# Eight-core transformer block: v projected behind the first stacks, warming matmuls at the start left out

## Chip, cores, metric

The kernel runs on all 8 cores of one Trainium2 chip, two dies of four cores. Each core works for itself: nothing is exchanged. The metric is device microseconds of the slowest core.

## What is computed

The input is x of 4 sequences of 1024 tokens with 128 features. A layer of attention with 16 heads of 8 features, then a mixture of experts (2 shared and 8 routed ones, the best 2 of the routed ones weighted for every token, hidden size 512):

```
x = x + attention(_layernorm(x), ...)     # own layernorm inside, then:
    q = (xn @ Wq + bq); k = (xn @ Wk + bk); v = (xn @ Wv + bv)    # 16 heads of 8
    w = softmax(q k^T / sqrt(8));  y = w v
x = x + experts(_layernorm(x), ...)       # u + shared + gated routed experts, gelu, hidden 512
```

## The kernel before

A core owns 512 tokens (queries) of one sequence and reads all 1024 tokens of it (keys). Every engine has its own program, written out by hand in five functions, and the engines meet only at semaphores; within an engine the order of the code is the order of the work.

The part that the change touches is the first fifth, before and at the start of the attention loop:

- SyncE loads x in two halves, the constants (`given`, with the weights wq, wk, wv) and the weights of the experts.
- VectorE and ScalarE normalize the first half of x (`ln_stats` to `ln_apply`), TensorE turns it (`turn_x`, L1133) into a slot of PSUM, VectorE scales it into `xnT` (`ln_weights`, L809). TensorE projects q and the first half of k (`project`, L1139), then v of that half (`project_v`, L1145). The second half follows, with the second half of k (`project(2)`).
- q and k are each split into three bf16 parts, so that bf16 matmuls keep the precision: `part0` (L657) and `part1` (L662) on ScalarE, `remainder` (L831) and `part2` (L837) on VectorE; `part2(1)` sets the second count of `parts_ready`. For the second half of k, POOL takes the last part (L514, `second_ready`).
- `build(n)` (L1177, three bf16 matmuls of 512 columns) picks the parts of a pair of heads into a stack; nine stacks are built for the first three pairs, in the order BUILD_ORDER, into the banks BUILD_BANKS. ScalarE copies each (`keep_build`, L679 and L681), except the first keys, which VectorE copies (L852). The copy has to be done before the bank is written again.
- `scores(s)` (L1201) writes step s of 64 into one of two slots of PSUM; `maxima(s)` on VectorE (L859) reduces it to row maxima, and gives the slot back. Four steps make a unit (a pair of heads for 256 queries). After step 3 `whole_max` (L864) gives the maxima of unit 0, POOL splits them, `rows_of_max` (L1261, L1264) puts them beside the stacks, `set_bias` (L691) copies that, and only then may `shifted(0, 0)` (L1229) make the shifted scores that ScalarE exponentiates (L724).
- From there TensorE's loop over steps s issues in a row: `shifted` of step s, `scores` of step s + 8, and `weigh` (L1249, probabilities times v, from step 5). Its first five steps hold two warming matmuls each (`keep_warm`, L1122, on a tile of zeros) in the place of `weigh`.
- v leaves PSUM by `take_v` on VectorE (L842), one half after maxima(1), one after maxima(3). Bank 5 is handed from v to build(4), which waits for it.

TensorE runs warming matmuls too before the first turn (14), after both turns (2 each) and before the first build (2). In the text below S is the start of maxima(0).

Of the kernel before, what the change touches and what calls it, by code (L numbers as in the profile page):

```python
# [25 lines left out]
ACT = mybir.ActivationFunctionType  # L26
AX = mybir.AxisListType

P = 128
CORES = 8  # L30
B, T, D = 4, 1024, 128
H, DH = 16, 8
# [50 lines left out]
BUILT = 3  # L83
# [2 lines left out]


BUILD_ORDER = ((0, 0), (0, 1), (1, 0), (0, 2), (1, 1), (1, 2), (2, 0), (2, 1), (2, 2))
BUILD_BANKS = (7, 3, 7, 4, 5, 7, 4, 5, 7)
FIRST_KEYS = BUILD_ORDER.index((0, 1))  # L90

BUILD_BEHIND = {1: 2, 2: 1, 3: 2, 4: 1, 5: 1}
# [4 lines left out]
TWO_ONES = struct.unpack("f", struct.pack("I", 0x3F803F80))[0]  # L97


WARM_FIRST, WARM_TURNED, WARM_STACKS, WARM_STEP = 14, 2, 2, 2  # L100

E_SHARED, E_ROUTED, TOPK = 2, 8, 2
EXPERTS = E_SHARED + E_ROUTED
# [67 lines left out]
def kept(j):  # L171

    return j + 1 - (j > FIRST_KEYS)
# [29 lines left out]
def transformer_block(nc, x, consts, picks, w1, w2, out):  # L203
    with ExitStack() as ctx:
# [103 lines left out]
        gates_place = (exp_ring[(exp_item(CHUNKS * UNITS - 1) + 1) % EXP_BANKS], misc)  # L308

        build_bank = lambda j: bank[BUILD_BANKS[j]]  # L310
        up_ps, y_ps = bank[0:4], bank[4:7]
        out_ps = (misc, bank[0], bank[1])

# [312 lines left out]
        def _(act):  # L626
# [32 lines left out]
            def part1(n):  # L659
                act.wait_ge(rest_done, n + 1)  # L660
                dst = q_parts[:, 1, :] if n == 0 else k_parts[:, 1, (n - 1) * HALF:n * HALF]
                nc.scalar.copy(dst, rest[:, n, :]).then_inc(part1_done, 1)  # L662
# [3 lines left out]
            ln_apply(1)  # L666
            part0(1)
            part1(0)
            part1(1)
            A(loaded[:, 1:2], zeros[:, 0:1], ACT.Exp)  # L670
            part0(2)

            def keep_build(n):
# [86 lines left out]
        def _(dve):  # L760
# [44 lines left out]
            def ln_weights(i):  # L805

                dve.wait_ge(consts_in, 16)
                dve.wait_ge(xt_full, i + 1)
                V.tensor_scalar(xnT[:, i * HALF:(i + 1) * HALF], bank[i][:, :], column("ln_g"), column("ln_b"), ALU.mult, ALU.add  # L809
                                ).then_inc(xnT_ready, 1)  # L810
# [17 lines left out]
            def remainder(n):  # L828
                dve.wait_ge(part0_done, n + 1)
                src = q_parts[:, 0, :] if n == 0 else k_parts[:, 0, (n - 1) * HALF:n * HALF]  # L830
                V.scalar_tensor_tensor(rest[:, n, :], bank[2 + n][:, :], column("bq" if n == 0 else "bk"), src,  # L831
                                       ALU.add, ALU.subtract).then_inc(rest_done, 1)
# [6 lines left out]
            def take_v(i):  # L839
                dve.wait_ge(v_full, i + 1)  # L840
                shape = [P, TILES // 2, H, DH]
                V.tensor_tensor(vst[:, 4 * i:4 * i + 4, :, 0:DH], bank[5 + i][:, :].rearrange("p (t h d) -> p t h d", h=H, d=DH),  # L842
                                matrix("bv").rearrange("p (h d) -> p h d", d=DH).unsqueeze(1).to_broadcast(shape),
                                ALU.add).then_inc(v_ready, 1)

            remainder(0)
            remainder(1)
            ln_weights(1)
            part2(0)
            part2(1)  # L850
            remainder(2)
# [158 lines left out]

            for s in range(STEPS * UNITS):
                maxima(s)
                if s == 1:
                    take_v(0)
                if s % STEPS == STEPS - 1:
                    whole_max(s // STEPS)
                if s == STEPS - 1:
                    take_v(1)
                if s == O_AT:
                    normalise(0)  # L1020
                if 0 <= s - O_AT - 1 < FIRST_NORMS // 2:
                    for part in range(2 * (s - O_AT - 1), 2 * (s - O_AT)):
                        norms2(0, part)
                elif s == LAST_STEP - 2:
                    norms2(0, NORM_PARTS - 2)
# [91 lines left out]
        def _(pe):  # L1117
# [4 lines left out]
                    mm(place[:, :], cold[:, 0:P], cold[:, :], start=True, stop=True)  # L1122


            pe.wait_ge(cold_set, 1)
            keep_warm(WARM_FIRST)
            pe.wait_ge(ident_ready, 2)

            def turn_x(i):
# [12 lines left out]
            def project_v(i):  # L1142
                for t in range(4):
                    at = (4 * i + t) * P
                    last = mm(bank[5 + i][:, t * P:(t + 1) * P], xnT[:, at:at + P], matrix("wv"), start=True, stop=True)  # L1145
                last.then_inc(v_full, 1)

            turn_x(0)
            keep_warm(WARM_TURNED)
            pe.wait_ge(consts_in, 16)  # L1150
            pe.wait_ge(xnT_ready, 1)
            project(0)
            project(1)
            project_v(0)
            turn_x(1)
            keep_warm(WARM_TURNED)
            pe.wait_ge(xnT_ready, 2)
            project(2)
            project_v(1)

            def build(n):

                p, i = BUILD_ORDER[n]
                if n == 0:
                    pe.wait_ge(pick_ready, 1)
                if n < FIRST_KEYS + 1:
                    pe.wait_ge(parts_ready, i + 1)
                elif (p, i) == (0, 2):
                    pe.wait_ge(second_ready, 1)
                before = [j for j in range(n) if BUILD_BANKS[j] == BUILD_BANKS[n]]  # L1170
                if before:
                    pe.wait_ge(built, kept(before[-1]))
                elif BUILD_BANKS[n] == 5:
                    pe.wait_ge(v_ready, 1)
                for part in range(PARTS):
                    src = q_parts[:, part, :] if i == 0 else k_parts[:, part, (i - 1) * HALF:i * HALF]
                    last = mm(build_bank(n), pick[:, p, min(i, 1), part, :], src,  # L1177
                              start=(part == 0), stop=(part == PARTS - 1))
                last.then_inc(build_full, 1)

            keep_warm(WARM_STACKS, bank[1])
            for n in range(FIRST_KEYS + 1):
                build(n)


            def scores(s):
# [132 lines left out]
            for s in range(LEAD - 1):  # L1319
                scores(s)  # L1320
                for _ in range(BUILD_BEHIND.get(s, 0)):
                    build(n)
                    n += 1
            pe.wait_ge(v_ready, 2)
            rows_of_max(0)

            pe.wait_ge(built, kept(BUILT * BUILDS - 1))
            for u in range(UNITS):
                for d in range(STEPS):
                    s = STEPS * u + d  # L1330
                    shifted(u, d)
                    if s == 0:
                        scores(LEAD - 1)
                    if s + LEAD <= LAST_STEP:
                        scores(s + LEAD)
                    if d == ROWS_AT and u < UNITS - 1:
                        rows_of_max(u + 1)
                    if s == LAST_STEP:
                        up(0)
                        turn_gates(0)  # L1340
                    else:
                        for i in range(weighed(s), weighed(s + 1)):
                            weigh(*divmod(i, TILES))
                    if s < WEIGH_AT:
                        keep_warm(WARM_STEP, o_ps)
                    if s in TURN_STEPS:
                        turn_o(TURN_STEPS.index(s))
                    elif s == ROWS_STEP:
                        turn_rows(0)
                    elif s == SCORES_STEP:  # L1350
                        route_rows(0)
# [104 lines left out]
```

## Time and profile before

| | us |
|---|---|
| runs | 183.48 and 196.9, median 190.19 |
| the profiled execution, its time | 183.41 |
| its span on the slowest core (core 3) | 181.6 |
| spans of the eight cores | 179.7 to 181.6 |
| TensorE matmuls busy, core 3 | 167.3 (92%) |
| VectorE / ScalarE / POOL busy | 151.3 / 142.4 / 88.1 |

The time is that of the whole execution; the span goes from a core's first instruction to its last, and 1.8 us lie around it. The two runs lie 13.4 us apart; the profiled execution is beside the lower one, and all sums below are made against it. The profile shown is core 3's, unless a row says otherwise. The profile's TensorE durations reach from issue to the last result, so neighbours overlap; the distance from one start to the next is the rate. The granted clock of a stretch is given as a share of 2.4 GHz.

### The profile page before, as it was taken

What the parts mean: (1) busy time and instruction counts of PE and PEld (TensorE: products, weight loads), DVE (VectorE), ACT (ScalarE), POOL (GpSimd) and SP (SyncE); (2) the same over time, 40 slices, a digit from 0 to 9 for tenths busy, and PEclk for the clock granted to TensorE, in tenths of its full rate; (3) what the DMA queues carried; (4) which work ended last, traced back from release to release, by engine and by line L of the source; (5) the groups of instructions that cost most, each with busy time, mean ns of one, the idle gap of its engine ahead of it and who ended that gap; (6) DMA issues with size and microseconds to landing.
All of it is one profiled execution on the core that took longest, in us unless ns stands there. A gap on an engine that the chain in (4) does not pass through costs nothing.

```text
span 181.6 us, 4299 instructions; the slowest of 8 cores (179.7 to 181.6 us)
## 1 busy us (share of the span) xinstructions
PE 167.3 (92%) x1475; PEld 96.9 (53%) x1475; DVE 151.3 (83%) x289; ACT 142.4 (78%) x308; POOL 88.1 (49%) x192
## 2 busy tenths in 40 slices
PE   5887598999999999999899989999999999999991
PEld 2354132333333333343233344699998888889980
DVE  6767799999999999989999617289987996598993
ACT  4556546999999999969899984999759798958850
POOL 7400523877888888883446885011054320065420
PEclk9999999999999999999999996999999999999999
DMA  6794252337980000000000000043000004500011
GB/s 129 185 294 132 86 148 70 95 101 202 296 262 3 4 0 0 4 0 5 0 0 5 0 4 2 0 117 119 0 4 2 0 0 114 125 0 0 4 31 31
DMA packets 8958, 11.67 MB, mean 64 GB/s; under 512 B 712, under 2 KB 5288, under 8 KB 8936
## 3 DMA queue, kind: packets, MB, share of 16 engines
q1 hardware_dynamic: 8936, 11.39, 22.6%
q8 instruction: 12, 0.20, 0.5%
q14 instruction: 10, 0.08, 0.1%
HBM read 9.63 MB, written 1.75 MB: 63 GB/s over the span
## 4 chain that ended last, share of the span: by engine, by line
PE 63%; DVE 15%; ACT 8%; issue 6%; DMA 4%; POOL 1%; SPq 1%; POOLq 0%; DVEq 0%; ACTq 0%
PE bank L1249 17%; PE bank L1229 9%; PE slot L1201 5%; DVE halfmax L859 5%; ACT probs L724 5%; PE slot L1308 4%; PE bank L1365 4%; DMA given<-consts 4%; PE slot L1316 4%; PE slot L1315 4%; PE bank L1368 3%; PE bank L1367 3%; DVE hid_low L1037 2%; PE bank L1261 2%; PE slot L1277 1%
## 5 line engine op out<-in xcount | busy, mean ns | idle before, releaser
L724 ACT ACTIVATE probs<-bank 128x512 f32<-128x512 f32 x128 | 69.7, 599 | 10.2 <-PE bank L1229 6.6
L859 DVE TENSOR_REDUCE halfmax<-slot 128x2 f32<-128x1024 f32 x64 | 75.1, 1219 | 2.3 <-PE slot L1201 1.9
L1037 DVE TENSOR_TENSOR hid_low<-hid,hid_high 128x256 fp32r<-128x256 f32 (+1 forms) x68 | 37.0, 568 | 10.2 <-ACT hid_high L748 9.4
L1249 PE MATMUL bank<-probs,vst 128*32 128x256 f32 x512 | 40.3, 397 | 1.1 <-ACT o_sb L698 1.0
L743 ACT ACTIVATE hid<-slot,given 128x256 f32<-128x256 f32 (+1 forms) x68 | 32.0, 513 | 6.0 <-PE slot L1316 6.0
L1229 PE MATMUL bank<-qs,ks 64*128 64x256 bf16 x256 | 27.4, 275 | 1.2 <-ACT qs L691 0.6
L1201 PE MATMUL slot<-ks,qs 64*128 64x512 bf16 x128 | 25.3, 378 | 2.8 <-DVE halfmax L859 1.7
L611 POOL TENSOR_TENSOR acc<-acc,gated 128x256 f32<-128x256 f32 (+1 forms) x11 | 11.0, 1003 | 28.4 <-DVE gated L1061 28.4
L748 ACT CAST hid_high<-hid 128x256 fp32r<-128x256 f32 (+1 forms) x55 | 23.4, 459 | 0.0
L1229 PEld LDWEIGHTS bank<-qs,ks 64*128 64x128 bf16 x256 | 8.7, 94 | 27.3 <-ACT probs L724 19.0
L1365 PE MATMUL bank<-hid_high,w_high 128*128 128x256 f32 (+1 forms) x68 | 21.2, 311 | 0.6 <-DVE hid_low L1037 0.6
L1308 PE MATMUL slot<-rT_high,w_high 128*128 128x256 f32 (+1 forms) x68 | 21.1, 310 | 0.0
L1368 PE MATMUL bank<-hid_high,w_low 128*128 128x256 f32 (+1 forms) x68 | 20.5, 301 | 0.0
L1367 PE MATMUL bank<-hid_low,w_high 128*128 128x256 f32 (+1 forms) x68 | 20.5, 301 | 0.0
L1316 PE MATMUL slot<-rT_high,w_low 128*128 128x256 f32 (+1 forms) x68 | 20.5, 301 | 0.0
L1315 PE MATMUL slot<-rT_low,w_high 128*128 128x256 f32 (+1 forms) x68 | 20.4, 301 | 0.0
L1249 PEld LDWEIGHTS bank<-probs,vst 128*32 128x32 f32 x512 | 11.1, 109 | 17.2 <-ACT probs L724 9.0
L617 POOL TENSOR_SCALAR hid_high<-hid 128x256 fp32r<-128x256 f32 x13 | 6.6, 509 | 17.7 <-ACT hid L743 17.6
L1365 PEld LDWEIGHTS bank<-hid_high,w_high 128*128 128x128 f32 x68 | 12.8, 189 | 1.8 <-DVE hid_low L1037 1.2
L1308 PEld LDWEIGHTS slot<-rT_high,w_high 128*128 128x128 f32 x68 | 12.8, 189 | 1.5 <-ACT hid L743 0.7
L547 POOL TENSOR_TENSOR w_low<-w_raw,w_high 128x512 fp32r<-128x512 f32 x10 | 12.7, 1271 | 1.2
L543 POOL TENSOR_TENSOR w_low<-w_raw,w_high 128x512 fp32r<-128x512 f32 x10 | 12.7, 1270 | 1.2
(169 smaller groups left out, 242.9 us busy)
## 6 DMA issues: line engine op xcount, KB each, us to landing
w_raw<-w SPq DMA_DIRECT2D x20, 256.0 KB, 6.9
gate_in<-gates_scr SPq DMA_DIRECT2D x2, 640.0 KB, 5.6
ks<-k_scr SPq DMA_DIRECT2D x10, 96.0 KB
gate_in<-gates_scr SPq DMA_DIRECT2D x2, 384.0 KB, 5.0
x_res<-x SPq DMA_DIRECT2D x2, 256.0 KB, 3.2
k_scr<-k_parts SPq DMA_DIRECT2D x1, 480.0 KB, 3.5
qs<-q_scr SPq DMA_DIRECT2D x10, 48.0 KB
k_scr<-k_parts SPq DMA_DIRECT2D x1, 320.0 KB, 4.2
```

The lines of the kernel that those rows point to most:

```text
L724: held(A(probs[:, u % PROBS_RING, 2 * d + a, :], exp_bank(m), ACT.Exp, scale=SCALE), s2_full, m + 1).then_inc(exp_done, 1)
L743: held(A(hid[:, n % 2, k, 0:size], up_ps[k][:, 0:size], ACT.Gelu, bias=column("b1", e * HCH + k)), up_full, HCH * n + k + 1).then_inc(gelu ...
L859: held(V.tensor_reduce(halfmax[:, u % 2, :, tile, half], max_slot[max_item(s) % SLOTS][:, :, :], AX.X, ALU.max), s1_full, 2 * (s + 1)).the ...
L1037: ins = V.tensor_tensor(hid_low[:, n % 2, k, 0:size], hid[:, n % 2, k, 0:size], hid_high[:, n % 2, k, 0:size].bitcast(F32), ALU.subtract)
L1201: ins = mm(max_slot[max_item(s) % SLOTS][:, a, :], qs[rows, p, at:at + P], ks[rows, p, half * HALF:(half + 1) * HALF], start=True, stop=True)
L1229: ins = mm(exp_bank(m)[:, i * QUERIES:(i + 1) * QUERIES], ks[rows, p, c * P:(c + 1) * P], qs[rows, p, g * QUERIES:(g + 1) * QUERIES], star ...
L1249: last = mm(o_ps[VCOLS * h:VCOLS * (h + 1), 0:QUERIES], vst[:, c, head, :], probs[:, u % PROBS_RING, c // 2 * 2 + a, at], start=(c == 0), ...
L1308: ins = mm(up_ps[k][:, 0:size], high, rT_high[:, cs], start=True, stop=False)
L1315: mm(up_ps[k][:, 0:size], high, rT_low[:, cs], start=False, stop=False)
L1316: mm(up_ps[k][:, 0:size], low, rT_high[:, cs], start=False, stop=True).then_inc(up_full, 1)
L1365: held(mm(result, high, hid_high[:, n % 2, k, 0:size], start=(k == 0), stop=False), low_done, HCH * n + k + 1)
L1367: mm(result, high, hid_low[:, n % 2, k, 0:size], start=False, stop=False)
```

## The change

`project_v(0)` moves behind the first two builds, `project_v(1)` behind shifted(0, 0) of step 0, where it writes bank 7 instead of bank 6. `take_v(0)` moves behind maxima(3), `take_v(1)` behind maxima(6). Builds use banks 7 and 4 in turn. VectorE turns the second half (`ln_weights(1)`) ahead of `remainder(1)`; ScalarE issues the load of the Exp table ahead of `part1(1)`. The 20 warming matmuls outside the attention loop go, and those of its steps 0 to 2; steps 3 and 4 keep theirs.

```diff
-BUILD_BANKS = (7, 3, 7, 4, 5, 7, 4, 5, 7)
+BUILD_BANKS = (7, 3, 7, 4, 7, 4, 7, 4, 7)
-WARM_FIRST, WARM_TURNED, WARM_STACKS, WARM_STEP = 14, 2, 2, 2
+WARM_STEP = 2
+WARM_FROM = 3
+        v_bank = (bank[5], bank[7])
...
             part1(0)
+            A(loaded[:, 1:2], zeros[:, 0:1], ACT.Exp)
             part1(1)
-            A(loaded[:, 1:2], zeros[:, 0:1], ACT.Exp)
...
             remainder(0)
+            ln_weights(1)
             remainder(1)
-            ln_weights(1)
...
                 maxima(s)
-                if s == 1:
-                    take_v(0)
                 if s % STEPS == STEPS - 1:
                     whole_max(s // STEPS)
                 if s == STEPS - 1:
+                    take_v(0)
+                elif s == STEPS + 2:
                     take_v(1)
...
-            pe.wait_ge(cold_set, 1)
-            keep_warm(WARM_FIRST)
             pe.wait_ge(ident_ready, 2)
...
             turn_x(0)
-            keep_warm(WARM_TURNED)
             pe.wait_ge(consts_in, 16)
             pe.wait_ge(xnT_ready, 1)
             project(0)
             project(1)
-            project_v(0)
             turn_x(1)
-            keep_warm(WARM_TURNED)
             pe.wait_ge(xnT_ready, 2)
             project(2)
-            project_v(1)
...
-            keep_warm(WARM_STACKS, bank[1])
             for n in range(FIRST_KEYS + 1):
                 build(n)
+            project_v(0)
...
                     shifted(u, d)
                     if s == 0:
+                        pe.wait_ge(built, kept(BUILT * BUILDS - 1))
+                        project_v(1)
                         scores(LEAD - 1)
...
-                    if s < WEIGH_AT:
+                    if WARM_FROM <= s < WEIGH_AT:
```

TensorE's program from its start to the first scores, before (L1122 the warming matmuls, L1133 `turn_x`, L1139 `project`, L1145 `project_v`, L1177 `build`, L1201 `scores`; a row's x is its number of matmuls):

```order
L1122 MATMUL bank<-cold 128x512 x14
L1133 MATMUL slot<-ident,xn 128x128 x4
L1122 MATMUL bank<-cold 128x512 x2
L1139 MATMUL slot<-xnT,given 128x512 x2
L1145 MATMUL bank<-given,xnT 128x128 x4
L1133 MATMUL slot<-ident,xn 128x128 x4
L1122 MATMUL bank<-cold 128x512 x2
L1139 MATMUL bank<-xnT,given 128x512
L1145 MATMUL bank<-given,xnT 128x128 x4
L1122 MATMUL slot<-cold 128x512 x2
L1177 MATMUL bank<-q_parts,pick 128x512 x3
L1177 MATMUL slot<-k_parts,pick 128x512 x3
```

and with the change (the same operations at L1134, L1140, L1172, L1146 and L1196):

```order
L1134 MATMUL slot<-ident,xn 128x128 x4
L1140 MATMUL slot<-xnT,given 128x512 x2
L1134 MATMUL slot<-ident,xn 128x128 x4
L1140 MATMUL bank<-xnT,given 128x512
L1172 MATMUL bank<-q_parts,pick 128x512 x3
L1172 MATMUL slot<-k_parts,pick 128x512 x3
L1146 MATMUL bank<-given,xnT 128x128 x4
L1196 MATMUL slot<-ks,qs 128x512 x4
```

The first half's v has gone from between the first k and the second turn to between build(1) and the first scores. The second half's v, on the same engine, stands at the entry of the attention loop (L1224 `shifted`):

```order
L1224 MATMUL bank<-qs,ks 128x256 x4
L1146 MATMUL bank<-given,xnT 128x128 x4
L1196 MATMUL slot<-ks,qs 128x512 x4
L1224 MATMUL bank<-qs,ks 128x256 x4
L1196 MATMUL slot<-ks,qs 128x512 x2
```

It now stands behind the first shifted scores and ahead of scores(7), where nothing stood before.

VectorE from `remainder(0)` to the maxima of unit 1, before (L831 `remainder`, L809 `ln_weights`, L859 `maxima`, L842 `take_v`):

```order
L831 SCALAR_TENSOR_TENSOR rest<-slot,given,q_parts 128x512
L831 SCALAR_TENSOR_TENSOR rest<-slot,given,k_parts 128x512
L809 TENSOR_SCALAR xnT<-slot,given 128x512
L837 TENSOR_TENSOR q_parts<-rest,q_parts 128x512
L837 TENSOR_TENSOR k_parts<-rest,k_parts 128x512
L831 SCALAR_TENSOR_TENSOR rest<-bank,given,k_parts 128x512
L852 TENSOR_SCALAR ks<-slot,given 128x512
L859 TENSOR_REDUCE halfmax<-slot 128x2 x2
L842 TENSOR_TENSOR vst<-bank,given 128x64x8
L859 TENSOR_REDUCE halfmax<-slot 128x2 x2
L864 TENSOR_REDUCE negmax<-halfmax 128x4
L842 TENSOR_TENSOR vst<-bank,given 128x64x8
```

and with the change, from the second `ln_weights`:

```order
L812 TENSOR_SCALAR xnT<-slot,given 128x512
L834 SCALAR_TENSOR_TENSOR rest<-slot,given,k_parts 128x512
L840 TENSOR_TENSOR q_parts<-rest,q_parts 128x512
L840 TENSOR_TENSOR k_parts<-rest,k_parts 128x512
L834 SCALAR_TENSOR_TENSOR rest<-bank,given,k_parts 128x512
L855 TENSOR_SCALAR ks<-slot,given 128x512
L862 TENSOR_REDUCE halfmax<-slot 128x2 x4
L867 TENSOR_REDUCE negmax<-halfmax 128x4
L845 TENSOR_TENSOR vst<-bank,given 128x64x8
L862 TENSOR_REDUCE halfmax<-slot 128x2 x3
L845 TENSOR_TENSOR vst<-bank,given 128x64x8
L862 TENSOR_REDUCE halfmax<-slot 128x2
```

The same instructions; the two transfers of v now stand behind the fourth and the seventh maxima instead of behind the second and the fourth.

## Rows read from the trace of the kernel before

**Rows 1.** Spans and granted clock of the cores.

```profile
core 0: 179.7 us, clock 0.996
...
core 3: 181.6 us, clock 0.989
...
core 6: 181.2 us, clock 0.989
```

**Rows 2.** Timelines: start, length, engine, line, what; cores 0, 2, then 3.

```profile
1.86 5.96 PE L1122 MATMUL bank<-cold 128*128 128x512 bf16 x14 [1.86 <-DVE cold L763]
...
1.86 4.61 PE L1122 MATMUL bank<-cold 128*128 128x512 bf16 x14 [1.86 <-DVE cold L763]
...
8.66 0.59 PE L1122 MATMUL bank<-cold 128*128 128x512 bf16 x2
```

**Rows 3.** Timeline of f32 weighing, and a stretch: length, busy, granted clock, DMA, GB/s.

```profile
103.65 0.61 PE L1249 MATMUL bank<-probs,vst 128*32 128x256 f32 x8
...
109.36 1.08 PE L1249 MATMUL bank<-probs,vst 128*32 128x256 f32 x8
...
110.00:112.00 2.00, 2.00 (x18) 0.50 0.00 0
```

**Rows 4.** Timeline, 8 to 20 us: from the first turn to the first scores.

```profile
8.20 0.63 PE L1133 MATMUL slot<-ident,xn 128*128 128x128 f32 x4 [0.67 <-DVE xn L802]
...
9.13 0.81 DVE L809 TENSOR_SCALAR xnT<-slot,given 128x512 f32<-128x512 f32 x1 [0.40 <-DMA given<-consts]
...
10.08 1.96 PE L1139 MATMUL slot<-xnT,given 128*128 128x512 f32 x4 [0.83 <-DVE xnT L809]
...
11.28 0.69 ACT L657 ACTIVATE q_parts<-slot,given 128x512 bf16<-128x512 f32 x1 [0.48 <-PE slot L1139]
...
11.87 0.87 ACT L645 ACTIVATE xn<-x_res,small 128x128 f32<-128x128 f32 x2
11.88 1.05 PE L1145 MATMUL bank<-given,xnT 128*128 128x128 f32 x8
...
14.09 0.80 DVE L809 TENSOR_SCALAR xnT<-slot,given 128x512 f32<-128x512 f32 x1
14.26 0.62 ACT L662 CAST k_parts<-rest 128x512 bf16<-128x512 f32 x1 [0.45 <-DVE rest L831]
...
14.90 1.28 ACT L670 ACT_TABLE_LOAD   x1
...
15.41 0.69 DVE L837 TENSOR_TENSOR k_parts<-rest,k_parts 128x512 bf16<-128x512 f32 x1
...
17.94 0.81 PE L1177 MATMUL slot<-k_parts,pick 128*128 128x512 bf16 x3
...
18.79 0.75 DVE L852 TENSOR_SCALAR ks<-slot,given 128x512 bf16<-128x512 f32 x1 [0.96 <-PE slot L1177]
```

**Rows 5.** Timeline, 20 to 32 us: the maxima and what stands between them.

```profile
20.24 2.36 DVE L859 TENSOR_REDUCE halfmax<-slot 128x2 f32<-128x1024 f32 x2 [0.70 <-PE slot L1201]
...
22.51 0.68 DVE L842 TENSOR_TENSOR vst<-bank,given 128x512 f32<-128x512 f32 x1
...
22.73 0.39 PE L1201 MATMUL slot<-ks,qs 64*128 64x512 bf16 x2 [0.93 <-DVE halfmax L859]
...
23.18 2.58 DVE L859 TENSOR_REDUCE halfmax<-slot 128x2 f32<-128x1024 f32 x2
...
25.80 0.16 DVE L864 TENSOR_REDUCE negmax<-halfmax 128x4 f32<-128x8 f32 x1
...
25.88 0.69 DVE L842 TENSOR_TENSOR vst<-bank,given 128x512 f32<-128x512 f32 x1
...
29.22 0.40 PE L1229 MATMUL bank<-qs,ks 64*128 64x256 bf16 x4 [0.55 <-ACT qs L691]
...
31.23 1.22 DVE L859 TENSOR_REDUCE halfmax<-slot 128x2 f32<-128x1024 f32 x1
```

**Rows 6.** Timeline, at 37 us: scores(14) waits for a maximum.

```profile
37.22 0.10 PEld L1201 LDWEIGHTS slot<-ks,qs 64*128 64x128 bf16 x2 [0.24 <-DVE halfmax L859]
```

More of the change, by code:

```diff
@@ L841, in take_v @@
                 shape = [P, TILES // 2, H, DH]
-                V.tensor_tensor(vst[:, 4 * i:4 * i + 4, :, 0:DH], bank[5 + i][:, :].rearrange("p (t h d) -> p t h d", h=H, d=DH),
+                V.tensor_tensor(vst[:, 4 * i:4 * i + 4, :, 0:DH], v_bank[i][:, :].rearrange("p (t h d) -> p t h d", h=H, d=DH),
                                 matrix("bv").rearrange("p (h d) -> p h d", d=DH).unsqueeze(1).to_broadcast(shape),
@@ L1144, in project_v @@
                     at = (4 * i + t) * P
-                    last = mm(bank[5 + i][:, t * P:(t + 1) * P], xnT[:, at:at + P], matrix("wv"), start=True, stop=True)
+                    last = mm(v_bank[i][:, t * P:(t + 1) * P], xnT[:, at:at + P], matrix("wv"), start=True, stop=True)
                 last.then_inc(v_full, 1)
             turn_x(0)
-            keep_warm(WARM_TURNED)
             pe.wait_ge(consts_in, 16)
@@ L1172, in build @@
                     pe.wait_ge(built, kept(before[-1]))
-                elif BUILD_BANKS[n] == 5:
-                    pe.wait_ge(v_ready, 1)
                 for part in range(PARTS):
@@ L1323, in _ @@
                     n += 1
-            pe.wait_ge(v_ready, 2)
             rows_of_max(0)
-            pe.wait_ge(built, kept(BUILT * BUILDS - 1))
+            pe.wait_ge(v_ready, 1)
             for u in range(UNITS):
@@ L1343, in _ @@
                             weigh(*divmod(i, TILES))
-                    if s < WEIGH_AT:
+                    if WARM_FROM <= s < WEIGH_AT:
+                        if s == WARM_FROM:
+                            pe.wait_ge(cold_set, 1)
+                            pe.wait_ge(v_ready, 2)
                         keep_warm(WARM_STEP, o_ps)
```

## Prediction

> **What bounds the kernel now.** I read four views: the spans of the cores, the timeline of the first 32 us, the timeline around 37 and 109 us, and the stretches with their granted clock.
>
> First, the cores. Core 0 spans 179.7 us, the slowest, core 3, 181.6 us, and core 6 has 181.2 us; those two have a granted clock of 0.989, core 0 one of 0.996 [rows 1]. On core 3 the clock reads 0.50 from 110 to 112 us, and eight records of f32 weighing take 1.08 us there instead of 0.61 us just before [rows 3]. So the clock's lower level, 1.2 GHz, doubles f32 work, and a fall of it at the end of attention costs a core some 1.9 us. The time is that of the slowest core, so it has such a fall in it.
>
> Second, the start. The 14 warming matmuls of 512 columns take 5.96 us on core 0, which is 0.43 us each: 512 columns at 1.2 GHz. On core 2 they take 4.61 us. Later two of them take 0.59 us together, the last result's delay included [rows 2]. So each core starts at the lower level although the stretches there read 1.00, and rises after 3 to 6 us of dense work, at another time on each core. The warming matmuls pay for this rise while TensorE has nothing else to do, until the first turn at 8.20 us [rows 4].
>
> Third, the prologue. A chain through three engines leads to the first scores: xnT at 9.13, q and k projected from 10.08 (two matmuls, 1.96 us), ScalarE's part of q at 11.28, two rows of the second half normalized from 11.87 to 12.74, the second turn behind project_v(0), xnT again at 14.09, project_v(1) ahead of the builds, build(1) at 17.94, its copy at 18.79 [rows 4], maxima(0) at S = 20.24 [rows 5].
>
> Fourth, what S sets. From 20.24 on VectorE is hardly idle: two maxima, take_v(0), two maxima, take_v(1), and so on to the ninth maximum at 31.23 [rows 5]. One maximum takes 1.16 to 1.18 us (2.36 for two). TensorE can issue scores(s) only when a slot is given back, and as all its work is in one queue, shifted(s) of the following step waits too. That still happens at 37.22, where scores(14) waits 0.24 us for a maximum [rows 6]. Hence a delay of the maxima up to there passes to the end almost whole.
>
> **The change part by part.**
>
> *Clock.* Without the 14 matmuls the first turn starts at 1.2 GHz. Turning has no row at the lower level; the turn is 0.63 us [rows 4], so it costs between 0 and 0.63 us more. I take 0.3, of which VectorE sees 0.17, as it waited for the constants until 9.13 in any case: xnT ends at 10.1 instead of 9.94. The two projections are f32. Warm they take 1.96 us, of which 2 x 0.85 is streaming (512 columns, four passes, 2.4 GHz, which agrees with that row), so cold 2 x 1.71. From 10.25: q ready at 10.25 + 1.71 + 0.35 = 12.3, k at 14.0. At full clock q was ready at 11.28.
>
> *Second turn.* ScalarE: part0(0) 12.3 to 13.0, two rows (0.87) to 13.8. TensorE is free of project(1) at 13.7 and can turn at 13.9, against a start near 12.9 before. project_v(0) is gone from here: 1.05 us [rows 4], some 0.9 of it in the queue. It gains nothing by itself, since ScalarE gave the rows only at 12.74 before. VectorE then turns at once, as it now stands ahead of remainder(1): xnT at 14.6 to 15.4 when the clock has risen, 15.0 to 15.8 when not. Before it was 14.09 to 14.9. project(2) starts at 15.55 (15.95), its result is there at 16.7 warm, 18.0 cold.
>
> *ScalarE and the parts.* part0(1) from 14.0 to 14.7, part1(0) to 15.3, then the table load. It takes 1.28 us and 0.2 for the activation it serves [rows 4], so to 16.85; only then part1(1), 0.62 us, to 17.45, and part2(1) on VectorE, 0.69 us: parts_ready(2) at 18.2, against 16.1 (15.41 + 0.69) before. build(0) fits in at 17.4. build(1) starts at 18.4 in place of 17.94; it was late before only because project_v(1) and warming matmuls stood ahead of it. Moving the table load forward costs 1.5 us on this chain, and the deferral of v pays 1.1 of it.
>
> *S.* Two cases. If the clock has risen by 18 us: build(1) 18.4, copy 0.85 later at 19.25 and 0.75 long, scores at 20.25, S = 20.7: +0.46. project_v(0), 0.9 us from 19.05, ends at 19.95 and hides behind that copy. If it rises only near 19: project(2) runs to 17.7, build(0) to 19.0, build(1) to 19.7, project_v(0) to 20.6, copy to 20.65, scores 20.9: S + 1.1.
>
> *Maxima.* Behind S, scores(2) stood at 22.73 whatever VectorE did: it needs a stack copied, and a maximum could begin at 23.18. take_v(0) at 22.51 lay in that hole [rows 5]. Now the hole stays empty (0.6 us), and take_v(0) follows the fourth maximum. Relative to S: maxima(2) at 2.9, the fourth ends at 5.25 (before 5.5), take_v(0) to 6.0, maxima(4) to (6) to 9.5. take_v(1) needs project_v(1), which stands behind shifted(0, 0). That comes at S + 8.75 (before 29.22, S + 8.98, since the row maxima are ready 0.3 earlier), plus 0.4 for itself and 0.9 for v: v is there at S + 10.1. VectorE waits 0.6 us, take_v(1) ends at 10.8, maxima(7) at 12.0, whole_max 0.16, and the ninth maximum starts at S + 12.2, where it was S + 11.0 [rows 5]. That is +1.2: two holes of 0.6 us. Bounds: 0, if both are filled as before; 2 x 0.69 + 0.9 = 2.3, if neither transfer nor the projection hides.
>
> *The rest.* The warming matmuls of steps 0 to 2 lay in waits for VectorE: 0. Builds in two banks wait for the copy two builds back; before they followed one another without that wait. I find 0 to 0.2 each for five builds, hidden behind the maxima: 0. The removed wait of build(4) for take_v gains 0.3, counted above. Nothing behind step 16 is changed.
>
> *Sum.* S + 0.46 to 1.1, maxima + 1.2, less 0.1 for the slack at 37 us: +1.55 (early rise) to +2.2 us (late rise). The slowest of eight cores is more often a late one, and one whose clock falls at 109 us as now; I take +1.9. Against the profiled execution's 183.41: 185.3. The median of the two runs shown, 190.19, lies between 183.48 and 196.9; the sum belongs to the lower.
>
> What a page says of this: the Trainium skill, "TensorE: Matmul & The Clock Gate" (Part 1, What's actually happening), has it that the throttled state is the default and activity releases it, and a note of the same part puts the cost of the ramp at under 1% of a typical span. The starts in [rows 2] agree with the first. By the second an estimate for the clock alone is under 1.8 us here.
>
> **The rivals.**
>
> *The deferral pays.* VectorE's holes do not open, because v's projection is ready earlier or the loop has more slack than the wait at 37 us shows. Then only S counts: +0.46, less the earlier row maxima (0.3): +0.2, 183.6. With the early rise on the slowest core and no fall at 109 us it would be 179.9 + 1.8 + 0.5 = 182.2. For it: shifted(0, 0) does come earlier relative to S. Against: VectorE's row of maxima has no idle time to give the two holes back, and the wait [rows 6].
>
> *No cold price.* The change does not do what it says to the clock: it is up when the first projection starts, after the turn. Then turning is bound by ScalarE at 12.75, xnT at 13.5, but the table load still makes part1(1) end at 16.1: build(1) 17.05, S = 19.35, -0.9. With the holes +0.3: 183.7. For it: one row of the granted clock reads 1.00 throughout. Against: 0.43 us per warming matmul.
>
> *The clock stays down.* The other side. The first turn, projections and second turn are 8.2 to 14.9 us with gaps of a microsecond each side; if on the slowest core neither they nor project(2) and build(0) (15.95 to 19.0) raise the clock, it stays at 1.2 GHz through the first stacks: build(0) 17.75 to 19.05, build(1) to 20.35, project_v(0) 1.7 us to 22.05, now longer than the copy which hid it, scores 22.2, S = 22.7: +2.45; with the holes +3.65: 187.1, exactly at 2%. It decides from the point where the clock is still down at 20.4 us. If it stays so through the other seven builds (0.65 us each, four of them between scores), add 2 to 3: 189 to 190. For it: the rise took up to 6 us of unbroken matmuls before. Against: cold work is twice as long and leaves few gaps after 15.95.
>
> **How the numbers follow.** Forecast 0.58, deferral pays 0.17, no cold price 0.10, clock stays down 0.15. The forecast's own range is 184.4 to 186.4. The whole range is 183.0 to 187.8: the lower end takes most of the two cheap rivals, the upper the first form of the dear one. A measurement of this kernel can tell about 2%, 3.7 us, from no change: 179.7 to 187.1. Nothing in the profile gives 3.7 us back (0.02 for the unforeseen); above 187.1 lies most of the third rival (0.10), the rest is within 2% (0.88).
>
> **What would show it.** In the profile after: the first projections some 3.4 to 3.7 us from 10.2; the table load ahead of part1(1) and ended near 16.9; build(1) at 18.4 or later; the first maximum at 20.7 to 21.3; VectorE idle twice, some 0.5 us before the third maximum and 0.6 us before the second take_v; the ninth maximum near 33. If the ninth maximum comes at 33 and the span does not grow by over 1 us, then the pass from the maxima to the end is wrong. If the first maximum comes before 20.4, the cold price or the table load is. If TensorE's bf16 matmuls are still 0.43 us apart at 20.4, the third rival holds.

## The result, and the profile after

The changed kernel takes 186.02 us (median of 7 runs, 185.82 to 186.7) against 183.52 us for the kernel before on the same chips; the ratio is 1.0148 (95% interval 1.0126 to 1.017). It is slower by 2.5 us in the medians, which is under 2%. The predicted time was 185.3 us; the median is 0.7 us above it, the profiled execution (186.11 us) 0.8 us. The 190.19 us shown ahead of the prediction is the middle of 183.48 and one slow run of 196.9; the six runs that there are now give 183.52.

The spans and granted clocks of the cores after the change:

```profile
core 0: 183.0 us, clock 0.988
...
core 5: 184.3 us, clock 0.989
...
core 7: 184.1 us, clock 0.981
```

Against [rows 1], where six cores span about 180 us, now every core spans at least 182.9 us and has a clock under 0.99. The slowest is core 5. Its timeline, from the first turn to the first scores (start, length, engine, line, what):

```profile
8.20 1.09 PE L1134 MATMUL slot<-ident,xn 128*128 128x128 f32 x4 [8.20 <-DVE xn L805]
...
9.40 0.81 DVE L812 TENSOR_SCALAR xnT<-slot,given 128x512 f32<-128x512 f32 x1 [0.67 <-PE slot L1134]
...
10.35 3.75 PE L1140 MATMUL slot<-xnT,given 128*128 128x512 f32 x4 [1.07 <-DVE xnT L812]
...
12.50 0.69 ACT L660 ACTIVATE q_parts<-slot,given 128x512 bf16<-128x512 f32 x1 [1.43 <-PE slot L1140]
...
14.09 1.09 PE L1134 MATMUL slot<-ident,xn 128*128 128x128 f32 x4
...
15.29 0.81 DVE L812 TENSOR_SCALAR xnT<-slot,given 128x512 f32<-128x512 f32 x1 [1.24 <-PE slot L1134]
15.42 1.28 ACT L672 ACT_TABLE_LOAD   x1
...
16.85 0.62 ACT L665 CAST k_parts<-rest 128x512 bf16<-128x512 f32 x1
...
17.57 0.69 DVE L840 TENSOR_TENSOR k_parts<-rest,k_parts 128x512 bf16<-128x512 f32 x1 [0.21 <-ACT k_parts L665]
18.09 1.49 PE L1172 MATMUL bank<-q_parts,pick 128*128 128x512 bf16 x3
...
19.36 1.02 PE L1172 MATMUL slot<-k_parts,pick 128*128 128x512 bf16 x3
...
20.22 1.05 PE L1146 MATMUL bank<-given,xnT 128*128 128x128 f32 x8
...
20.42 0.75 DVE L855 TENSOR_SCALAR ks<-slot,given 128x512 bf16<-128x512 f32 x1 [0.49 <-PE slot L1172]
...
21.88 2.36 DVE L862 TENSOR_REDUCE halfmax<-slot 128x2 f32<-128x1024 f32 x2 [0.70 <-PE slot L1196]
```

The same work stands in [rows 4]. A turn takes 1.09 us instead of 0.63, the two projections 3.75 instead of 1.96: the clock is down. It is still down in build(0), three matmuls in 1.49 us, and comes up in build(1), 1.02 us instead of 0.81. On core 0 build(0) is already at full clock, and the first maximum comes 1.1 us sooner. From core 0's timeline:

```profile
17.47 0.81 PE L1172 MATMUL bank<-q_parts,pick 128*128 128x512 bf16 x3 [0.16 <-DVE q_parts L840]
...
20.75 2.35 DVE L862 TENSOR_REDUCE halfmax<-slot 128x2 f32<-128x1024 f32 x2 [0.70 <-PE slot L1196]
```

Cores 0, 1, 3, 6 and 7 rise early like this (first maximum 20.54 to 21.16; the highest two are cores 3 and 6, whose first turn starts 0.3 and 0.65 us later), cores 2, 4 and 5 late (21.66 to 21.88). Then the maxima of core 5, up to the ninth:

```profile
24.81 2.36 DVE L862 TENSOR_REDUCE halfmax<-slot 128x2 f32<-128x1024 f32 x2 [0.58 <-PE slot L1196]
...
27.28 0.69 DVE L845 TENSOR_TENSOR vst<-bank,given 128x512 f32<-128x512 f32 x1
...
27.89 3.48 DVE L862 TENSOR_REDUCE halfmax<-slot 128x2 f32<-128x1024 f32 x3
...
30.93 1.16 PE L1146 MATMUL bank<-given,xnT 128*128 128x128 f32 x8
...
32.20 0.69 DVE L845 TENSOR_TENSOR vst<-bank,given 128x512 f32<-128x512 f32 x1 [0.83 <-PE bank L1146]
...
34.08 0.39 PE L1196 MATMUL slot<-ks,qs 64*128 64x512 bf16 x2 [1.23 <-DVE halfmax L862]
...
34.13 2.35 DVE L862 TENSOR_REDUCE halfmax<-slot 128x2 f32<-128x1024 f32 x2
```

VectorE is idle 0.58 us before the third maximum and 0.83 us before take_v(1), which [rows 5] do not show; TensorE in its turn waits 1.23 us for the eighth maximum. From the first maximum to the ninth it is 12.25 us, against 10.99 before (31.23 - 20.24).

A fall of the clock is new. On core 0, TensorE works 3.78 of the 6 us from 28 us on (core 0 before: 5.03), and then is granted half the clock for a while (columns: stretch, length, busy, granted clock, DMA share, GB/s):

```profile
28.00:34.00 6.00, 3.78 (x33) 1.00 0.29 83
34.00:38.00 4.00, 3.30 (x19) 0.67 0.30 96
```

Seven cores have it. Core 5, the slowest, does not; it falls at the end of attention, as core 3 did in [rows 1, 3]:

```profile
33.00:39.00 6.00, 4.11 (x33) 1.00 0.31 93
109.00:115.00 6.00, 5.29 (x41) 0.74 0.01 4
```

**A rule for all runs.** Take from each core's span the start of its ninth maximum. Before, six cores give 148.7 us (core 0: 179.7 - 31.0), and the two whose clock falls near 110 us 150.2 and 150.4. Core 5 after gives 184.3 - 34.1 = 150.2. Cores without a fall after the ninth maximum give 148.6 to 148.8 in the other runs too, with that maximum anywhere from 29.7 (e7) to 34.1 us (e9). So what happens before the ninth maximum passes to the end one for one, and the comparison of the two slowest cores is complete:

| core 5 after against core 3 before | us |
|---|---|
| first maximum 21.88, was 20.24 | +1.64 |
| ninth minus first 12.25, was 10.99 | +1.26 |
| span minus ninth 150.2, was 150.4 (both with a fall near 110 us) | -0.2 |
| span 184.3, was 181.6 | +2.7 |

### The profile page after: what moved, and what is told of

Its sections match the earlier page's. It is cut to its first block, busy times and chain, and to the rows that moved or that the text cites. A ratio compares the mean times of both kernels' runs of the same rounds, so it can differ in the third digit from the quotient of the medians.

```text
span 184.3 us, 4248 instructions; the slowest of 8 cores (182.9 to 184.3 us)
## 1 busy us (share of the span) xinstructions
PE 163.6 (89%) x1449; PEld 95.6 (52%) x1449; DVE 151.3 (82%) x289; ACT 142.4 (77%) x308; POOL 88.1 (48%) x192
## 3 DMA queue, kind: packets, MB, share of 16 engines
q1 hardware_dynamic: 8936, 11.39, 22.3%
## 4 chain that ended last, share of the span: by engine, by line
PE 66%; DVE 14%; ACT 10%; issue 6%; POOL 1%; POOLq 1%; DVEq 0%; ACTq 0%
PE bank L1244 16%; PE bank L1224 9%; PE slot L1196 6%; DVE halfmax L862 5%; ACT probs L727 4%; PE slot L1303 4%; PE bank L1364 4%; PE slot L1311 4%; PE slot L1310 4%; PE bank L1367 3%; PE bank L1366 3%; PE bank L1172 3%; PE slot L1140 2%; DVE hid_low L1040 2%; PE bank L1256 1%
## 5 line engine op out<-in xcount | busy, mean ns | idle before, releaser
L1224 PE MATMUL bank<-qs,ks 64*128 64x256 bf16 x256 | 27.4, 275 | 1.2 <-ACT qs L694 0.6
L1196 PE MATMUL slot<-ks,qs 64*128 64x512 bf16 x128 | 25.2, 379 | 3.8 <-DVE halfmax L862 3.4
L1224 PEld LDWEIGHTS bank<-qs,ks 64*128 64x128 bf16 x256 | 8.8, 94 | 26.3 <-ACT probs L727 18.1
L1364 PE MATMUL bank<-hid_high,w_high 128*128 128x256 f32 (+1 forms) x68 | 21.2, 311 | 0.6 <-DVE hid_low L1040 0.6
L1303 PE MATMUL slot<-rT_high,w_high 128*128 128x256 f32 (+1 forms) x68 | 21.1, 311 | 0.1
L1367 PE MATMUL bank<-hid_high,w_low 128*128 128x256 f32 (+1 forms) x68 | 20.5, 302 | 0.0
L1311 PE MATMUL slot<-rT_high,w_low 128*128 128x256 f32 (+1 forms) x68 | 20.5, 301 | 0.0
L1366 PE MATMUL bank<-hid_low,w_high 128*128 128x256 f32 (+1 forms) x68 | 20.5, 301 | 0.0
L1310 PE MATMUL slot<-rT_low,w_high 128*128 128x256 f32 (+1 forms) x68 | 20.4, 301 | 0.0
```

The costliest lines, as they stand in the source:

```text
L1196: ins = mm(max_slot[max_item(s) % SLOTS][:, a, :], qs[rows, p, at:at + P], ks[rows, p, half * HALF:(half + 1) * HALF], start=True, stop=True)
L1224: ins = mm(exp_bank(m)[:, i * QUERIES:(i + 1) * QUERIES], ks[rows, p, c * P:(c + 1) * P], qs[rows, p, g * QUERIES:(g + 1) * QUERIES], star ...
L1303: ins = mm(up_ps[k][:, 0:size], high, rT_high[:, cs], start=True, stop=False)
L1310: mm(up_ps[k][:, 0:size], high, rT_low[:, cs], start=False, stop=False)
L1311: mm(up_ps[k][:, 0:size], low, rT_high[:, cs], start=False, stop=True).then_inc(up_full, 1)
L1364: held(mm(result, high, hid_high[:, n % 2, k, 0:size], start=(k == 0), stop=False), low_done, HCH * n + k + 1)
```

## The experiments

Three prices are to be told apart: the clock at the start, VectorE's holes, and the new fall near 35 us. The table gives all runs; "late" are cores whose first stacks are still built at the lower clock or that fell again before them.

| run | median us | ratio (95%) | first maximum | ninth - first | cores that fall near 35 / near 110 |
|---|---|---|---|---|---|
| before | 183.52 | 1 | 20.0 to 20.4 | 10.99 | 0 / 2 |
| after | 186.02 | 1.0148 (1.0126 to 1.017) | 20.5 to 21.9 | 12.26 | 7 / 2 |
| e1 front | 184.92 | 1.0109 (1.0061 to 1.0157) | 19.1 to 20.4 | 12.26 | 5 / 3 |
| e2 none | 185.47 | 1.0121 (1.0105 to 1.0137) | 21.2 to 22.4 | 10.99 | 0 / 5 |
| e3 steps | 183.48 | 1.0012 (0.9993 to 1.0031) | 20.0 (21.7, 21.8 on two) | 10.99 | 0 / 1 |
| e4 holes | 183.70 | 1.0019 (0.9998 to 1.0041) | 20.5 to 22.3 | 10.75 | 0 / 1 |
| e5 holes, steps | 183.60 | 1.0022 (1.0009 to 1.0035) | 20.3 to 21.8 | 10.75 | 0 / 3 |
| e6 front, holes, steps | 183.11 | 0.9978 (0.9955 to 1.0) | 18.9 to 20.3 | 10.92 | 0 / 3 |
| e7 all warm | 181.96 | 0.9914 (0.9881 to 0.9948) | 18.9 to 19.2 | 10.84 | 0 / 2 |
| e8 first hole | 186.47 | 1.0166 (1.0126 to 1.0206) | 20.4 to 22.1 | 12.26 | 4 / 5 |
| e9 warm from 1 | 186.11 | 1.0142 (1.0128 to 1.0156) | 20.5 to 22.0 | 12.26 | 0 / 3 |
| e10 old order | 183.16 | 0.9984 (0.9958 to 1.0009) | 19.15 (19.6 on one, 20.8 to 21.1 on three) | 10.84 | 0 / 5 |

Medians are each beside their own runs of the kernel before (183.3 to 183.5). The counts and starts are those of one profiled execution each; how many cores fall differs from one execution to the next.

**e1: the 14 warming matmuls back.**

```diff
+            pe.wait_ge(cold_set, 1)
+            keep_warm(14)
             pe.wait_ge(ident_ready, 2)
```

> The changed kernel with the 14 warming matmuls put back ahead of the first turn, nothing else. Theory (three prices: clock down at the first projections 1 to 1.6 us, two holes in VectorE's maxima 1.2 us, a new fall of the clock at 34 to 36 us 1.2 us): only the first goes. First maximum near 19.5 us, ninth near 31.7, the fall at 34 to 36 us still there on most cores, time 184.3 us (ratio to before 1.004). Rival (all of the 2.7 us is the clock at the start): time 183.3 or below, ratio 0.999 or less.

Measured: 184.92, 0.6 above the expectation. The rival (183.3 or below) falls: core 3, the only one whose start is repaired, still spans 181.2 us, with a ninth maximum at 31.38 and a fall near 35 us. Ninth minus first and the fall near 35 us are as expected; the start is not repaired on the other seven cores. Core 3 alone has its first maximum at 19.1; on the others the clock came up and fell again. On core 0 of this run:

```profile
6.00:10.00 4.00, 2.05 (x9) 1.00 0.95 272
10.00:13.50 3.50, 3.28 (x4) 0.52 0.91 300
```

and the projections, once more at half clock:

```profile
10.22 3.60 PE L1142 MATMUL slot<-xnT,given 128*128 128x512 f32 x4 [1.07 <-DVE xnT L812]
```

So the 14 warming matmuls alone do not hold the clock. e1 lacks the six others, two behind each turn and two ahead of the first build; e6 and e7 below try these six together. That on this core it is the two behind the first turn which are missing is argued from where the clock falls.

**e2: the kernel before without its 20 warming matmuls at the start.**

```diff
-WARM_FIRST, WARM_TURNED, WARM_STACKS, WARM_STEP = 14, 2, 2, 2
+WARM_FIRST, WARM_TURNED, WARM_STACKS, WARM_STEP = 0, 0, 0, 2
```

> The kernel before without the 20 warming matmuls outside the loop; v stays where it was, steps 0 to 2 keep their warming. Theory: the projections and project_v(0) run at 1.2 GHz, first maximum at 22.0 to 22.7 us instead of 20.2, no holes, no fall near 35 us; time 185.6 us (ratio 1.011). Rival (v's place is what costs, the start's clock does not): ratio within 0.003 of 1. A second rival (the deferral of v pays well when the clock is down): this kernel is slower than the changed one would be without its holes and its fall, by 1 us or more.

Measured: 185.47, as expected (185.6). Without holes and without the fall near 35 us, the cold start alone costs 2.1 us in this kernel. The second rival of the expectation, that the deferral pays well when the clock is down, holds too: this kernel is 1.9 us slower than e5, which has v behind the first stacks (and the changed kernel's order of ScalarE and VectorE). On core 3, project_v(0) takes 1.63 us and stands ahead of the second turn, which starts at 15.96 (12.88 in the kernel before):

```profile
14.50 1.63 PE L1145 MATMUL bank<-given,xnT 128*128 128x128 f32 x8
...
15.96 0.60 PE L1133 MATMUL slot<-ident,xn 128*128 128x128 f32 x4
```

**e3: the kernel before without the warming of steps 0 to 2.**

```diff
-                    if s < WEIGH_AT:
+                    if 3 <= s < WEIGH_AT:
```

> The kernel before without the warming matmuls of steps 0 to 2 of the loop (6 matmuls of 512 columns, 1.3 us of columns). Theory: TensorE is so little used at 29 to 34 us that the granted clock falls to 0.5 at 33 to 37 us on most cores, and a fall costs 1.0 to 1.5 us: 184.7 us, ratio 1.007. Rival (the fall needs VectorE's holes as well): no fall, ratio 1.000. Rival (a fall there is hidden behind VectorE's lead): fall in the rows, ratio 1.000.

Measured: no fall near 35 us, ratio 1.0012. My theory's part on this fails: the missing warming alone does not bring the fall. In this execution two cores had a late first maximum (21.7 and 21.8), though the start is untouched; their clock had fallen at 9 and at 10.5 us. The start of the kernel before, too, is at an edge.

**e5: holes filled, warming of steps 0 to 2 back, start still cold.** v's second half goes to bank 6, behind build(3), where TensorE waits for a copy anyway:

```diff
-        v_bank = (bank[5], bank[7])
+        v_bank = (bank[5], bank[6])
...
+                if s == 1:
+                    project_v(1)
-            pe.wait_ge(v_ready, 1)
+            pe.wait_ge(v_ready, 2)
...
-WARM_FROM = 3
+WARM_FROM = 0
```

and on VectorE take_v(0) behind maxima(1), take_v(1) behind whole_max(0), as in the kernel before.

> The changed kernel with take_v(0) back behind maxima(1), project_v(1) behind build(3) (bank 6), take_v(1) back behind maxima(3), and the warming of steps 0 to 2 back; the start stays without warming. Theory: two of three prices go, 186.0 - 1.2 - 1.2 = 183.6 us, ratio 1.001; ninth maximum at S + 11.0; no fall near 35 us. Rival (all of it is the clock at the start): 186.0, ratio 1.014.

Measured: 183.60. The number is met, the way there is not quite: ninth minus first fell by 1.5 us to 10.75, not by 1.2.

**e4: the same, without the warming of steps 0 to 2** (WARM_FROM = 3).

> The changed kernel with VectorE's two holes filled (take_v(0) behind maxima(1), project_v(1) behind build(3), take_v(1) behind maxima(3)) and still no warming in steps 0 to 2. Theory (a fall near 35 us needs the holes as well as the missing warming): ninth maximum at S + 10.75, no fall near 35 us, time 183.6 us (ratio 1.002). Rival (the missing warming alone does it, and the run without it from the kernel before was at its edge): fall at 33 to 36 us on some cores, time up to 184.9 us (ratio 1.009).

Measured: 183.70, no core falls near 35 us. With e3 this shows that the fall does not come without the holes.

**e9: holes left, warming of steps 1 and 2 back.**

```diff
-WARM_FROM = 3
+WARM_FROM = 1
```

> The changed kernel with the warming matmuls of steps 1 and 2 back (behind take_v(1), which they wait for as bank 7 is v's), nothing else; both holes stay. Theory (the fall near 35 us comes of too little TensorE work in the steps that wait for the maxima): the fall goes on most cores, ninth minus first maximum stays 12.25, a core without any fall spans ninth + 148.7; time 184.8 us (ratio 1.008), up to 185.5 if a late core falls near 110 us. Rival (the wait itself makes the fall, four matmuls do not help): fall stays on most cores, 186.0 us (1.014).

Measured: the fall near 35 us is gone on all eight cores, as the theory says, but the time has not changed: 186.11, where 184.8 was expected and 185.5 at most. The spans of the cores tell why. From the view of the cores of e9:

```profile
core 0: 181.4 us, clock 0.998
...
core 4: 182.9 us, clock 1.000
core 5: 184.4 us, clock 0.989
```

Core 0, which rose early and does not fall, spans 181.4 us (183.0 in the changed kernel, with the ninth maximum 0.26 us later: the fall had cost it 1.3 us). Core 5 rose late (first maximum 22.03) and falls near 110 us, as core 5 did before this edit:

```profile
33.00:39.00 6.00, 4.69 (x35) 1.00 0.33 106
109.00:115.00 6.00, 5.32 (x44) 0.75 0.02 4
```

The fall near 35 us needs both the holes and the missing warming; it lengthened seven cores and not the slowest. In three of the eight executions of the changed kernel on record the slowest core has a mean clock of 0.981, as core 7 with both falls has in the profiled one; there the fall near 35 us is part of the time. That e9, where no core has it, takes the same time says that it counts for little.

**e8: only take_v(0) back behind maxima(1).**

```diff
+                if s == 1:
+                    take_v(0)
                 if s % STEPS == STEPS - 1:
                     whole_max(s // STEPS)
-                if s == STEPS - 1:
-                    take_v(0)
-                elif s == STEPS + 2:
+                if s == STEPS + 2:
                     take_v(1)
```

> The changed kernel with take_v(0) back behind maxima(1), nothing else. Theory: only the first hole (0.6 us) goes; ninth maximum at S + 11.7; the fall near 35 us stays, since the longer wait of TensorE at 31 to 34 us is that of the second hole; time 185.4 us (ratio 1.011). Rival (either hole suffices for the fall, or both are needed): with the fall gone 184.1 us (1.004).

Measured: 186.47, nothing gained where 0.6 us was expected; ninth minus first stays 12.26. Core 1 of this run, VectorE:

```profile
24.41 0.68 DVE L845 TENSOR_TENSOR vst<-bank,given 128x512 f32<-128x512 f32 x1
...
27.91 3.49 DVE L862 TENSOR_REDUCE halfmax<-slot 128x2 f32<-128x1024 f32 x3 [0.28 <-PE slot L1196]
...
32.46 0.69 DVE L845 TENSOR_TENSOR vst<-bank,given 128x512 f32<-128x512 f32 x1 [1.07 <-PE bank L1146]
```

The transfer now lies in the first hole, but VectorE then waits 0.28 us more for scores and 0.24 us more for v (1.07 instead of 0.83). The ninth maximum is set by project_v(1), which waits for shifted(0, 0), and not by the work of VectorE: shifted(0, 0) starts 8.73 us behind the first maximum here and on core 5 of the changed kernel alike. So the holes are not two prices of 0.6 us that add up. While project_v(1) stands where it does, filling the first only moves where VectorE is idle. The second was not filled by itself in any run.

**e6: as e5, with the 14 warming matmuls ahead of the first turn.**

> The changed kernel with the holes filled, the warming of steps 0 to 2 and the 14 warming matmuls ahead of the first turn; none between the projections. A core's span is its ninth maximum + 148.7 us, + 1.5 for a fall near 110 us. Theory: first maximum at 19.1 to 20.4 us, as some cores fall again at 10 to 15 us; ninth + 10.75; slowest core 20.2 + 10.75 + 148.7 + 1.5, time 183.0 us (ratio 0.998). Rival (14 matmuls are enough to hold the clock up): first maximum at 19.1 on all cores, time 181.9 us (0.992).

Measured: 183.11, as expected. One core only (core 3) had its first maximum at 18.9; the rest fell at 10 to 15 us, as in e1.

**e7: as e6, with the warming between the projections too.**

```diff
             turn_x(0)
+            keep_warm(2)
...
             turn_x(1)
+            keep_warm(2)
...
+            keep_warm(2, bank[1])
             for n in range(FIRST_KEYS + 1):
                 build(n)
             project_v(0)
```

> As the run before it, with all the warming of the kernel before (14 ahead of the first turn, 2 behind each turn, 2 ahead of the first build): the new order of v alone, without its holes. Theory: no fall before 20 us, first maximum at 19.2 to 19.4 us, ninth at 30.0, spans 178.7 and with a fall near 110 us 180.2, time 182.0 us (ratio 0.993). Rival (VectorE and ScalarE set the second turn, so v was free where it stood): first maximum at 20.0, time 183.0 us (0.998).

Measured: 181.96 us, ratio 0.9914 (0.9881 to 0.9948), as expected. It beats both kernels. Its slowest core, core 4:

```profile
12.98 0.63 PE L1136 MATMUL slot<-ident,xn 128*128 128x128 f32 x4 [0.83 <-ACT xn L648]
...
13.72 0.81 DVE L812 TENSOR_SCALAR xnT<-slot,given 128x512 f32<-128x512 f32 x1 [0.78 <-PE slot L1136]
...
20.58 1.05 PE L1148 MATMUL bank<-given,xnT 128*128 128x128 f32 x8
...
21.45 0.68 DVE L845 TENSOR_TENSOR vst<-bank,given 128x512 f32<-128x512 f32 x1
```

The second turn waits for ScalarE's rows (0.83 us) and starts no sooner than in the kernel before (12.98 against 12.88 [rows 4]); build(1) comes at 16.88 in place of 17.94, and v's second half runs while TensorE would wait for a copy.

**e10: e7 with the order of ScalarE and VectorE as before the change.**

```diff
-            A(loaded[:, 1:2], zeros[:, 0:1], ACT.Exp)
             part1(1)
+            A(loaded[:, 1:2], zeros[:, 0:1], ACT.Exp)
...
-            ln_weights(1)
             remainder(1)
+            ln_weights(1)
```

> The fully warmed kernel with v behind the first stacks and no holes (ratio 0.991 in the run before), with the table load back behind part1(1) and ln_weights(1) back behind remainder(1). Theory (the second turn is the chain, and turning first brings it forward by the 0.75 us of remainder(1) less the wait for the turn): first maximum 0.5 us later, near 19.5, time 182.5 us (ratio 0.994). Rival (the stacks wait for the parts, which the new order delays): first maximum at 18.9 or earlier, ratio 0.991 or less.

Measured: 183.16 us, 1.2 us slower than e7. That median lies in a gap: six of the 12 runs take 182.1 to 182.6 us, near the expected 182.5, and six 183.7 to 184.3, each with a core of clock 0.981 or less, like cores 2 and 7 of the profiled one, which fall twice, at 15 and near 110 us. Where the clock held, the first maximum is at 19.15 on four cores, 0.2 us behind most of e7, not 0.5, and at 19.62 on core 1, whose first turn starts 0.5 us later. On three cores of the profiled execution, one of the six longer ones, the clock fell at 15 us, in the longer wait of TensorE between the second turn's warming and project(2); there it is at 20.8 to 21.1. Core 2:

```profile
15.08 2.05 PE L1142 MATMUL bank<-xnT,given 128*128 128x512 f32 x2 [1.10 <-DVE xnT L812]
...
16.92 1.06 PE L1125 MATMUL slot<-cold 128*128 128x512 bf16 x2
```

TensorE's wait of 1.10 us is 0.64 in e7. But the kernel before has the same 1.10 us ahead of its project(2) and no fall there; it has project_v(0) ahead of the second turn besides, where e7 and e10 let TensorE wait 0.83 us. Whether one of the waits or both together bring the fall, no run shows.

The cores whose clock held show what v's place does when the order is old in both. Core 0 of the kernel before:

```profile
12.67 0.63 PE L1133 MATMUL slot<-ident,xn 128*128 128x128 f32 x4
...
13.88 0.80 DVE L809 TENSOR_SCALAR xnT<-slot,given 128x512 f32<-128x512 f32 x1
...
17.73 0.81 PE L1177 MATMUL slot<-k_parts,pick 128*128 128x512 bf16 x3
```

and core 3 of e10:

```profile
12.68 0.63 PE L1136 MATMUL slot<-ident,xn 128*128 128x128 f32 x4 [0.83 <-ACT xn L648]
...
13.89 0.80 DVE L812 TENSOR_SCALAR xnT<-slot,given 128x512 f32<-128x512 f32 x1
...
16.85 0.81 PE L1176 MATMUL slot<-k_parts,pick 128*128 128x512 bf16 x3
```

Up to the second xnT they are the same; build(1) then comes 0.88 us sooner, and so does the first maximum (19.15 against 20.03). v's place pays only behind the second turn.

## Why the prediction was right in part

The step that failed is the term S with the late rise, +1.1 us in the sum and +1.64 measured; with it failed the step "The rest: 0", as the missing warming of steps 0 to 2 brought a fall of the clock that the prediction did not have, and the account of the two holes. The sum gave +1.9 us, and the two profiled slowest cores differ by 2.7.

**Steps that held.** The clock is down at the start and f32 work doubles (3.75 us for the projections, 3.7 forecast). The table load ends at 16.9 and the parts are there at 18.26 (18.2). With the early rise the first maximum is at 20.54 to 20.75 on cores 0, 1 and 7 (20.7), and at 21.04 and 21.16 on cores 3 and 6, which start later. Ninth minus first is 12.26 (12.2). A delay there passes to the end one for one (0.1 was taken off). The rival without a cold price and the one with the clock down until the later builds are both refuted by the rows of core 5: cold projections, warm from build(1).

**The term that was mis-sized: S with the late rise.** It was put at +1.1 and is +1.64. The turns cost 0.46 us each and not 0.3, which moves project(2) from 15.95 to 16.25 and build(0) from 17.75 to 18.09, which is 0.34 of the 0.54 us; and the rise comes after 19.36, not by 19, so that a part of build(1) is cold too (1.02 us against 0.81), which is the other 0.2. The late case's own sum would have been 2.2 + 0.5 = 2.7, the measured difference of the spans.

**The choice between the cases.** I took +1.9 between 1.55 and 2.2. The slowest of eight cores is not between them: in the profiled executions of the changed kernel, e8 and e9 it is a late core that also falls near 110 us. The mis-sized S (0.5) and this choice (0.3) are the 0.8 us by which the profiled execution was missed.

**The holes.** The size was right (1.26 for 1.2) and the account wrong: by e8 the ninth maximum waits for project_v(1), whatever the first hole holds, and filling both gives 1.5 us (12.26 to 10.75). In the time it gives 2.3 us (186.0 to 183.7, e4). The other 0.8 has a pattern in the rows: in the changed kernel, e8 and e9, five of nine late cores fall near 110 us too, in e4 and e5, where attention ends 1.5 us sooner, none of five. It is not simply a matter of when attention ends: in e2 five cores fall near 110 us with their ninth maximum at 32.7 to 33.4, while the late cores of e4 and e5, at 32.6 to 33.0, do not. What decides this fall stays open.

**"The rest: 0".** This was wrong as a step, and right as a number by luck. Leaving out the warming of steps 0 to 2 brought a fall of the clock on seven cores, 1.0 to 1.5 us on each, but only with the hole beside it (e3, e4), and the slowest core was not among them (e9).

**What v's place is worth.** With the start cold and no holes it is 1.9 us (e2 185.47, e5 183.60), and with the start warm 1.5 us (before 183.5, e7 181.96). Both include the new order of ScalarE and VectorE. With the old order e10 gives 0.2 us by its median and about 1.0 in the six of its runs without a core of two falls. The prediction's sentence that the deferral gains nothing in front of the second turn holds: with the old order xnT comes at 13.89, as before (13.88). The gain is at the builds, 0.88 us (e10); the new order adds some 0.3: counted from the first xnT, the first maximum comes 9.95 us later on core 4 of e7 and 10.22 on core 3 of e10. The change gave this back by taking the clock away and by putting v's second half behind the loop's first step.

## What to carry to other kernels

A matmul on zeros in front of idle time can be worth more than it seems, and so can those behind the turns (six in all, tried only together: e6 183.11, e7 181.96): it is the clock of the real work that follows which they buy, here 1.8 us of projections. When a piece of work is deferred, put it where its engine waits already (behind build(3)) and not behind the instruction that opens the next stage. With a time that is the slowest of eight cores, forecast the core with the worst meeting of events, and look in the others' rows for what the slowest hides.

## What the runs showed of the hardware

- The rise of the clock differs between cores of one execution: in the changed kernel cores 6 and 7 have it in the first projections (3.60 and 3.64 us) and the second turn (0.63), five cores are at full clock by build(0), and three not before 19 us. The 14 warming matmuls take between 4.6 and 6.0 us on cores 2 and 0 of the kernel before [rows 2].
- The clock fell near 35 us with no idle gap of TensorE above 1.3 us: on core 0 it was busy 3.78 of 6 us, and the longest wait was 1.23 us. The Trainium skill, "TensorE: Matmul & The Clock Gate" (Why this matters for your kernels), warns of long idle gaps between bursts; this trace shows a fall without one. With four matmuls more in the steps beside the hole (e9) the clock did not fall, though the wait of 1.23 us was still there. The busy time of such a stretch does not tell the cases apart either: on core 2 of e3 TensorE was busy 3.80 of the same 6 us, and the clock stayed up.
- A transposing f32 turn takes longer with the clock down: four took 1.09 us against 0.63, 0.46 us more.
- By the rule for all runs, the fall at the end of attention costs a core 1.3 to 1.7 us wherever it occurs (the prediction's 1.9 included a first maximum that was 0.2 us later), and one near 35 us 1.0 to 1.5.
